# One transformer layer and a quantised feed-forward: the largest normalised value taken from each row's largest and smallest sum, once for all batches

## The chip, the cores and the metric

One NeuronCore of a Trainium2 chip. The metric is the device time of one execution in microseconds; the profile names the engines PE (TensorE, with PEld for its weight loads), DVE (VectorE), ACT (ScalarE), POOL (GpSimd) and SP (SyncE, which issues the DMAs).

## The reference

16 batches. A token mixer on an image of 256 positions gives 256 rows of 256 features; 77 text rows are put behind them, which makes 333 rows. A gated linear attention layer with its feed-forward follows, and then a feed-forward whose input and hidden values are rounded to 8 bits with one scale for the whole tensor:

```python
h = concatenate([tok(x), txt], axis=1)
h = h + attn(_layernorm(h))
xn = _layernorm(h)                       # (h - mean) / sqrt(var + 1e-5), per row
scale = sigmoid(clip) * max(abs(xn)) / 127
xq = clip(round(xn / scale), -128, 127) * scale
...
h = h + ffn(xq)
```

So `max(abs(xn))` over all rows of all batches must be known before the first value can be rounded.

## The kernel before

Rows lie on the 128 partitions in three tiles (128, 128 and 77 rows). The sums `h` of all batches stay on chip in `h2[:, j, t, :]`. Two sets of work buffers and two sets of three PSUM banks alternate between batches; two more banks, MX and MY, serve the mixer.

The layer is cut into named steps, and each engine has a list (`ORDER_PE`, `ORDER_ACT`, `ORDER_DVE`, `ORDER_POOL`, lines 53 to 63) that says in which order it issues its steps in one turn. The function `layers` (line 367) walks the list once for each turn k from -1 to 18; turns 3 to 14 are a loop on the engine. Semaphores alone order the engines among each other; each engine issues strictly in the order of its list. Which batch a step works on in turn k is k minus its stage (`FRONT` -1, `FIRST` 0, `SECOND` 1, `THIRD` 2) and minus the number of `>` behind its name. `extra` hangs one-off work on a (turn, name) pair; it is called when the walk comes to that token, also where the step itself has no batch yet:

```python
                for token in order + ["end"]:
                    name = token.rstrip(">")
                    if isinstance(i, int) and (k, name) in extra:
                        extra[k, name]()
...
                    n = k - STAGE[name] - token.count(">")
                    if isinstance(i, int) and not 0 <= i * 2 + n < B:
                        continue
```

ScalarE has `late_in` at (-1, "xo"), a wait for 14 late constant loads, and `weights_in` at (0, "xn"), a wait for all layer weights. VectorE prepares the 8-bit weights in turn 0 (`row_scales`, `over_rows`, `round_weights`, `keep_up`, `keep_rest`), and TensorE turns them over at (0, "g1") and at the end of turn 0.

Steps that are spoken of below. TensorE: `kv0`, `kv1` (keys and values of the mixer, L558), `q` (L566), `den`, `num` (L572), `U`, `sc0` to `sc2` and `va0` to `va2` (attention), `wo01`, `wo2`, `u2t` (transposes, L603), `w10` to `w15` (first layer feed-forward matmul, six groups, L722), `w2a` to `w2c` (the second, L733), `q0`, `q1`, `k0`, `k1`, `g0`, `g1` (projections, L617), `ktr` (transposes, L653). `k1` writes the bank that `q0` filled and waits until `qt0` on VectorE has read it. ScalarE: `ek0`, `ek1`, `eq` and `xo` (mixer), `ep`, `em` (L898, L902: exponentials that wait for `dec`), `hl0` to `hl5` (L947, read `w10` to `w15`), `hs0` to `hs2` (L954, squares), `hn`, `ktm`, `eg0`, `eg1`, `l2`, `lm0`, `lm1`. VectorE: `ekv0`, `ekv1` (L1103), `tq` (L1112), `scan` (L1147) and `dec` (L1153), `qt0`, `qt1`, `kt0`, `kt1`, `lk0` to `lk2` (L1242), `add` (L1249, writes `h2`), `sta3` (row means and variances of `h2`), `at0` to `at2` (L1196, L1199), `egc`, `og`, `u`, `u2`. GpSimd: `xb` (L1412) and `xh` (L1418), additions of 128 x 768; `hg`; `r0` to `r3`, inverse roots. SyncE waits for `xh` of a batch before it loads text and, behind it, the next `x`.

For the largest value, `zn` (line 1257) normalises a batch's rows into the buffer `zn_out` and saves mean and inverse root; `zmx` (line 1266) reduces them to the largest absolute value, `zmax[:, j]`. After the last turn VectorE reduces `zmax`, and the scales and the rounding follow.

Of the kernel before, what the change touches and what calls it, by code (L numbers as in the profile page):

```python
# [17 lines left out]
T = L + TXT  # L18
TP = 3 * P
D = H * C  # L20
KC = D // P
TILES = 3
TILE = [(0, P), (P, P), (2 * P, TXT)]
# [25 lines left out]
          "w12 w13 w14 w15 hl0 hl1 hl2 hl3 hl4 hl5 lk0 lk1 lk2 hs0 hs1 hs2 w2a w2b w2c add sta3 r3").split()  # L49
THIRD = "zn zmx".split()  # L50
STAGE = {name: n - 1 for n, names in enumerate((FRONT, FIRST, SECOND, THIRD)) for name in names}
LOOPED = (3, 15)
ORDER_PE = (
    "kv0 kv1 U> sc0 q den va0 sc1 num va1 sc2 ut va2 xt ms0 lo ms1 z01 v01 wo2 wo01 q0 q1 v2 h0 u2t k0 w10 w11 w12 w13 w14 "
    "w15 k1 w2a ktr w2b w2c g0 g1 ").split()
ORDER_ACT = (
    "sq0> sq1> lm0> l2>> zl> lm1> X> zab0> zab1> zex> zln> vc> xn2> hl0> hl1> ep> hl2> em> hl3> hs0> hl4> hl5> hs1> hs2> "
    "hn> ktm> eg0> eg1> ek0 ek1 xo eq xn ").split()
ORDER_DVE = (
    "ekv0 ekv1 S at0 zn sta1 at1 tq u at2 rec ow0 ow1 ex y og x1 sta2 u2 scan dec lk0 qt0 lk1 zmx kt0 sta0 kt1 qt1 lk2 nm0 "  # L60
    "add sta3 egc ").split()
ORDER_POOL = (
    "xh> xb> r0> hg> r3> r1 r2 ").split()


def fusion_layer(nc, A, out):
    ctx = ExitStack()
    with ctx:  # L68
        def sb(name, shape, dt=F32):
            return ctx.enter_context(nc.sbuf_tensor(name, shape, dt))  # L70

        def sem(name):
            return ctx.enter_context(nc.semaphore(name))
# [22 lines left out]
        sc = sb("sc", [P, 6])  # L96
# [70 lines left out]
        for s in SLOTS:  # L167
# [844 lines left out]
        def _(dve):  # L1012
# [353 lines left out]
        def _(pool):  # L1366
# [34 lines left out]
            def r1(w, bk, j, q, s):  # L1401
# [94 lines left out]
```

## Time and profile before

| | |
|---|---|
| median of 3 runs | 1021.37 us (1019.77 to 1024.0) |
| profiled execution | 1023.03 us, its span 1021.2 us |
| busy: PE, DVE, ACT, POOL | 899.6, 686.1, 453.4, 291.1 us |
| mean granted TensorE clock | 0.946 |

In the profile a line such as L1147 is the source line of the instruction. In a timeline, each row gives the start in us from the start of the span, the time to the end of the group, engine, line, operation, written tile <- read tiles, shapes, the number of instructions and, in brackets, how long the engine had been idle before and who released it. A granted clock of 1.00 is 2.4 GHz, of 0.50 is 1.2 GHz. One turn takes 47.8 us in the steady part.

### The profile page before, as it was taken

How to read it: one execution, taken by the hardware profiler on the slowest of the kernel's cores; microseconds unless marked ns; L12 is line 12 of the kernel's file. 1: busy time of each engine (PE TensorE's matmuls, PEld its weight loads, DVE VectorE, ACT ScalarE, POOL GpSimd, SP SyncE). 2: the span in 40 equal slices, each digit the busy share in tenths (PEclk: the TensorE clock that was granted, in tenths of full speed). 3: DMA queues.
4: the chain of work that ended last, by engine and by line, in shares of the span. 5: the costliest groups of instructions: out<-in, count | busy, mean ns of one | idle time of the engine just before them, and what ended most of it. 6: DMA issues, size and time to landing. Idle time of an engine off the chain costs nothing. (4 is left out here: it accounts for less than half of the span.)

```text
span 1021.2 us, 14544 instructions
## 1 busy us (share of the span) xinstructions
PE 899.6 (88%) x4846; PEld 637.2 (62%) x4846; DVE 686.1 (67%) x1674; ACT 453.4 (44%) x838; POOL 291.1 (29%) x281
## 2 busy tenths in 40 slices
PE   4789999999999999999999999999989674777494
PEld 3566767677777777676767677777756352334252
DVE  3777677766767676767677766767645325888584
ACT  1234453535444444444353545444433124556690
POOL 2212222212131313212222212131302015994087
PEclk9799999999999999999999999999969676999698
DMA  6500000000000000000000000010000000000023
GB/s 173 152 1 19 6 24 1 25 2 24 0 24 0 24 0 24 0 24 24 0 24 0 24 0 24 0 24 0 3 1 1 1 0 1 0 0 1 12 94 110
DMA packets 18140, 22.04 MB, mean 22 GB/s; under 512 B 2765, under 2 KB 14526, under 8 KB 18110
## 3 DMA queue, kind: packets, MB, share of 16 engines
q1 hardware_dynamic: 18110, 21.66, 7.5%
q8 instruction: 16, 0.26, 0.1%
q14 instruction: 14, 0.11, 0.0%
HBM read 16.20 MB, written 5.46 MB: 21 GB/s over the span
## 5 line engine op out<-in xcount | busy, mean ns | idle before, releaser
L1391 POOL TENSOR_TENSOR arena<-arena,poolc 128x3 f32<-128x3 f32 (+1 forms) x48 | 38.8, 808 | 496.9 <-DVE arena L1098 496.9
L733 PE MATMUL bank<-wts,arena 128*128 128x256 f32 (+1 forms) x576 | 129.5, 379 | 0.7 <-ACT arena L947 0.7
L617 PE MATMUL bank<-arena,wts 128*128 128x333 f32 x384 | 120.0, 448 | 1.5 <-DVE arena L1164 0.8
L722 PE MATMUL bank<-arena,wts 128*128 128x333 f32 x384 | 115.4, 457 | 2.3 <-ACT arena L940 1.2
L733 PEld LDWEIGHTS bank<-wts,arena 128*128 128x128 f32 (+1 forms) x576 | 100.1, 176 | 24.0 <-issue 1.2
L644 PE MATMUL bank<-wts,arena 128*128 128x256 f32 x384 | 96.0, 394 | 8.2 <-DVE arena L1217 8.2
L722 PEld LDWEIGHTS bank<-arena,wts 128*128 128x128 f32 x384 | 73.6, 195 | 44.2 <-ACT arena L940 10.5
L644 PEld LDWEIGHTS bank<-wts,arena 128*128 128x128 f32 x384 | 72.1, 194 | 33.6 <-DVE arena L1217 14.8
L617 PEld LDWEIGHTS bank<-arena,wts 128*128 128x128 f32 x384 | 71.5, 190 | 30.7 <-DVE arena L1164 1.3
L1249 DVE TENSOR_TENSOR h<-bank,arena 128x256 f32 (+3 forms) x48 | 17.3, 416 | 94.7 <-PE bank L733 94.7
L947 ACT ACTIVATE arena<-bank,b1c 128x333 f32<-128x333 f32 x96 | 51.2, 534 | 41.7 <-PE bank L722 41.7
L572 PE MATMUL bank<-wts,arena 128*128 128x256 f32 x256 | 65.0, 400 | 1.7 <-ACT arena L845 1.7
L784 PE MATMUL bank<-wts,wgT 128*128 128x333 bf16 (+1 forms) x192 | 43.6, 333 | 23.4 <-DVE arena L1315 22.4
L990 ACT ACTIVATE wts<-bank,c 128x333 f32<-128x333 f32 x88 | 46.8, 541 | 38.7 <-PE bank L784 37.0
L865 ACT ACTIVATE arena<-bank,cols 128x333 f32<-128x333 f32 x32 | 18.4, 626 | 99.2 <-PE bank L603 99.2
L1315 DVE SCALAR_TENSOR_TENSOR arena<-bank,c,wts 128x333 f32 (+1 forms) x88 | 47.0, 560 | 18.7 <-ACT wts L990 17.6
L1242 DVE SCALAR_TENSOR_TENSOR arena<-arena 128x666 f32<-128x666 f32 x48 | 40.6, 846 | 26.6 <-ACT arena L947 26.6
L572 PEld LDWEIGHTS bank<-wts,arena 128*128 128x128 f32 x256 | 49.9, 199 | 10.9 <-ACT arena L845 2.3
L1116 DVE RECIPROCAL arena<-arena 128x512 f32<-128x512 f32 x16 | 53.4, 3340 | 0.0
L1223 DVE SCALAR_TENSOR_TENSOR arena<-arena,bank 128x256 f32<-128x256 f32 x48 | 20.2, 476 | 49.3 <-PE bank L644 49.3
L1403 POOL TENSOR_TENSOR arena<-arena,poolc 128x6 f32<-128x6 f32 x16 | 21.2, 1325 | 109.5 <-DVE arena L1096 109.5
L954 ACT ACTIVATE arena<-arena 128x666 f32<-128x666 f32 x48 | 36.1, 753 | 35.9 <-DVE arena L1242 35.9
(183 smaller groups left out, 1811.8 us busy)
## 6 DMA issues: line engine op xcount, KB each, us to landing
arena<-in_x SPq DMA_DIRECT2D x32, 256.0 KB, 3.4
out<-wts SPq DMA_DIRECT2D x16, 256.0 KB
wts<-in_W SPq DMA_DIRECT2D x2, 768.0 KB, 9.4
arena<-in_txt SPq DMA_DIRECT2D x16, 77.0 KB
out<-wts SPq DMA_DIRECT2D x16, 77.0 KB
arena<-in_w_down SPq DMA_DIRECT2D x1, 704.0 KB, 8.0
arena<-in_w_gate SPq DMA_DIRECT2D x1, 640.0 KB, 7.4
arena<-in_w_up SPq DMA_DIRECT2D x1, 640.0 KB, 6.8
```

The lines of the kernel that those rows point to most:

```text
L572: last = mm(bank[:, c * L:(c + 1) * L], src[:, st, c * P:(c + 1) * P], ew[:, st, :], start=(st == 0), stop=(st == 1))
L617: last = mm(bk[b][:, 0:T], W[:, k, m * P:(m + 1) * P], w.xn[:, k, 0:T], start=(k == 0), stop=(k == KC - 1))
L644: last = mm(bk[b][:, (t % 2) * D:(t % 2 + 1) * D], a[:, k, t * P:(t + 1) * P], W[:, k, :], start=(k == 0), stop=(k == KC - 1))
L722: last = mm(bk[(m + 2) % 3][:, 0:T], W1[:, k, m * P:(m + 1) * P], w.xn2[:, k, 0:T], start=(k == 0), stop=(k == KC - 1))
L733: last = mm(bk[2 - t][0:n, 0:D], w.hid[:, k, t0:t0 + n], W2[:, k, :], start=(k == 0), stop=(k == MC - 1), skip_group_check=True)
L784: last = mm(bank[rows, 0:T], w_[:, k, a * P:min(FF, (a + 1) * P)], xq[par][b][:, k, 0:T], start=(k == 0), stop=(k == KC - 1))
L947: a_(w.hid[:, m, :], bk[(m + 2) % 3][:, 0:T], ACT.Identity, bias=b1c[:, m:m + 1]).then_inc(hl_ready, 1)
L990: a_(sg[u % 3], PS[2 * (u % 3)][:, 0:T], ACT.Silu, scale=c12[:, 0, a:a + 1]).then_inc(silu_ready, 1)
L1116: v.reciprocal(tq, tq).then_inc(tqr_ready, 1)
L1242: stt(hh, hh, 0.01, hh, ALU.mult, ALU.max).then_inc(lk_ready, 1)
L1315: stt(hidden[:, i, u, :], PS[2 * (u % 3) + 1][:, 0:T], c12[:, 1, a:a + 1], sg[u % 3], ALU.mult, ALU.mult).then_inc(hidn_ready, 1)
L1391: g.tensor_tensor(w.rs[:, 0, 0:n], w.pw[:, 0, 0:n], poolc[:, 0:n], ALU.pow).then_inc(sem_r, 1)
```

## The change

`zn` and `zmx` go, and with them `zn_out` and `zmax`. A new step `zx` reduces the sums of a batch to the largest and the smallest of each row. `sta3` also saves the means, and the GpSimd step `r3` writes its inverse roots straight into `r2`. After the last turn five operations on 128 x 48 values form the largest of (largest - mean) and (mean - smallest), times the inverse root. `sta1` waits for `r3` of two batches before. The order lists of all four engines are rewritten; a list that starts at another step has one `>` more on the steps that now stand in the following turn.

```diff
-THIRD = "zn zmx".split()
+THIRD = "zx".split()
 STAGE = {name: n - 1 for n, names in enumerate((FRONT, FIRST, SECOND, THIRD)) for name in names}
 LOOPED = (3, 15)
 ORDER_PE = (
-    "kv0 kv1 U> sc0 q den va0 sc1 num va1 sc2 ut va2 xt ms0 lo ms1 z01 v01 wo2 wo01 q0 q1 v2 h0 u2t k0 w10 w11 w12 w13 w14 "
-    "w15 k1 w2a ktr w2b w2c g0 g1 ").split()
+    "kv0 kv1 U> sc0 q den va0 sc1 num va1 sc2 ut va2 xt ms0 lo ms1 z01 v01 wo01 wo2 q0 q1 v2 h0 u2t k0 w10 w11 w12 k1 w13 "
+    "g0 w14 w15 g1 w2a w2b w2c ktr ").split()
 ORDER_ACT = (
-    "sq0> sq1> lm0> l2>> zl> lm1> X> zab0> zab1> zex> zln> vc> xn2> hl0> hl1> ep> hl2> em> hl3> hs0> hl4> hl5> hs1> hs2> "
-    "hn> ktm> eg0> eg1> ek0 ek1 xo eq xn ").split()
+    "hl0>> ep>> em>> hl1>> hl2>> hl3>> hl4>> hs0>> hl5>> hs1>> eg0>> hs2>> eg1>> hn>> ktm>> ek0> l2>> ek1> eq> xo> xn> sq0> "
+    "sq1> lm0> zl> lm1> X> zab0> zab1> zex> zln> vc> xn2> ").split()
 ORDER_DVE = (
-    "ekv0 ekv1 S at0 zn sta1 at1 tq u at2 rec ow0 ow1 ex y og x1 sta2 u2 scan dec lk0 qt0 lk1 zmx kt0 sta0 kt1 qt1 lk2 nm0 "
-    "add sta3 egc ").split()
+    "sta3> ekv0 ekv1 S at0 sta1 at1 u tq at2 rec y ow0 ex ow1 og x1 sta2 u2 scan dec qt0 kt0 qt1 lk0 zx sta0 lk1 lk2 nm0 "
+    "kt1 egc add ").split()
 ORDER_POOL = (
-    "xh> xb> r0> hg> r3> r1 r2 ").split()
+    "hg>> r3>> r1> xb> r2> r0> xh> ").split()
...
-            v.memset(zmax[:], 0.0).then_inc(h2_ready, 2)
+            v.memset(hx[:], 0.0).then_inc(h2_ready, 2)
...
+                if not (isinstance(j, int) and j < 2):
+                    dve.wait_ge(r3_ready, j - 1)
                 dve.wait_ge(h1_ready, j + 1)
...
-
-            def zn(w, bk, j, q, s):
-                dve.wait_ge(r3_ready, j + 1)
-                for t in range(TILES):
-                    n = TILE[t][1]
-                    ts_(zn_out[0:n, t, :], h2[0:n, j, t, :], w.mv[0:n, t, 0:1], w.rs[0:n, 0, t:t + 1],
-                        ALU.subtract, ALU.mult)
-                v.tensor_copy(mv2[:, j, :, :], w.mv)
-                v.tensor_copy(r2[:, j, :], w.rs[:, 0, :]).then_inc(z_ready, 1)
-
-            def zmx(w, bk, j, q, s):
-                dve.wait_ge(z_ready, j + 1)
-                v.tensor_reduce(zmax[:, bass.ds(j, 1)], zn_out.rearrange("p a b -> p (a b)"), AX.X, ALU.max,
-                                apply_absolute_value=True).then_inc(zmx_ready, 1)
+                v.tensor_copy(mv2[:, j, :, :], w.mv).then_inc(z_ready, 1)
+
+            def zx(w, bk, j, q, s):
+                dve.wait_ge(h2_ready, j + 3)
+                for dst, op in ((hx, ALU.max), (hm, ALU.min)):
+                    last = v.tensor_reduce(dst[:, bass.ds(j * TILES, TILES)], h2[:, j, :, :], AX.X, op)
+                last.then_inc(hx_ready, 1)
 
...
-            dve.wait_ge(zmx_ready, B)
-            v.tensor_reduce(sc[:, 0:1], zmax[:], AX.X, ALU.max).then_inc(zmax_ready, 1)
+            dve.wait_ge(z_ready, B)
+            dve.wait_ge(hx_ready, B)
+            mean = mv2[:].rearrange("p a b c -> p (a b) c")[:, :, 0]
+            tt(hx[:], hx[:], mean, ALU.subtract)
+            tt(hm[:], mean, hm[:], ALU.subtract).then_inc(zmx_ready, 1)
+            dve.wait_ge(zmx_ready, 1)
+            tt(hx[:], hx[:], hm[:], ALU.max).then_inc(zmx_ready, 1)
+            dve.wait_ge(r3_ready, B)
+            dve.wait_ge(zmx_ready, 2)
+            tt(hx[:], hx[:], r2[:].rearrange("p a b -> p (a b)"), ALU.mult).then_inc(zmx_ready, 1)
+            dve.wait_ge(zmx_ready, 3)
+            v.tensor_reduce(sc[:, 0:1], hx[:], AX.X, ALU.max).then_inc(zmax_ready, 1)
...
-            g.memset(zn_out, 0.0).then_inc(prep_pool, 1)
+            last.then_inc(prep_pool, 1)
...
+            def r3(w, bk, j, q, s):
+                pool.wait_ge(pw3_ready, j + 1)
+                g.tensor_tensor(r2[:, j, :], w.pw[:, 0, :], poolc[:, 0:TILES], ALU.pow).then_inc(r3_ready, 1)
```

## Rows read from the trace of the kernel before

**Rows 1.** Busy time by stretch: length, PE, PEld, DVE, ACT, POOL, clock, DMA share, GB/s.
```profile
90.00:420.00 330.00, 324.99 (x1749) 238.69 (x1748) 235.31 (x633) 149.26 (x296) 74.58 (x70) 1.00 0.05 13
```

**Rows 2.** Timeline, TensorE in one steady turn: start, length, instruction, count.
```profile
432.95 7.00 PE L722 MATMUL bank<-arena,wts 128*128 128x333 f32 x24
...
439.79 1.28 PE L617 MATMUL bank<-arena,wts 128*128 128x333 f32 x4
...
443.49 0.60 PE L653 MATMUL bank<-ident,arena 128*128 128x128 f32 x4
...
449.11 2.40 PE L617 MATMUL bank<-arena,wts 128*128 128x333 f32 x8
...
451.35 1.95 PE L558 MATMUL bank<-arena 65*128 65x128 f32 x16
```

**Rows 3.** Timeline of the same turn: VectorE, GpSimd and ScalarE.
```profile
430.77 3.16 DVE L1147 TENSOR_TENSOR_SCAN arena<-arena 128x333 f32<-128x333 f32 x2
...
433.96 2.15 DVE L1153 TENSOR_TENSOR arena<-arena 128x256 f32<-128x256 f32 x3
...
430.94 2.28 POOL L1418 TENSOR_TENSOR arena<-arena 128x768 f32<-128x768 f32 x1 [1.18 <-DVE arena L1234]
...
434.38 0.54 ACT L947 ACTIVATE arena<-bank,b1c 128x333 f32<-128x333 f32 x1 [1.48 <-PE bank L722]
...
436.36 0.76 ACT L898 ACTIVATE arena<-arena 128x666 f32<-128x666 f32 x1 [0.32 <-DVE arena L1156]
...
437.22 0.51 DVE L1164 TENSOR_TENSOR arena<-bank,arena 128x333 f32<-128x333 f32 x1
...
439.52 0.95 DVE L1268 TENSOR_REDUCE zmax<-arena 128x768 f32 x1
```

**Rows 4.** Timeline, VectorE in turn 0: scan and `dec`.
```profile
52.89 1.59 DVE L1147 TENSOR_TENSOR_SCAN arena<-arena 128x333 f32<-128x333 f32 x2 [1.18 <-ACT arena L894]
...
54.52 0.99 DVE L1153 TENSOR_TENSOR arena<-arena 128x256 f32<-128x256 f32 x3
```

**Rows 5.** Timeline, start of the next steady turn: VectorE and TensorE.
```profile
449.43 1.08 DVE L1249 TENSOR_TENSOR h<-bank,arena 128x256 f32 x3 [5.74 <-PE bank L733]
...
452.46 0.51 DVE L1177 TENSOR_SCALAR arena<-arena 128x666 f32<-128x666 f32 x1 [0.28 <-ACT arena L910]
...
453.76 0.42 DVE L1103 TENSOR_TENSOR arena<-bank,arena 128x256 f32<-128x256 f32 x1 [0.32 <-ACT arena L838]
...
456.25 0.75 DVE L1196 TENSOR_TENSOR arena<-bank,causal 128x256 f32<-128x256 f32 x2
...
457.56 0.66 PE L699 MATMUL bank<-arena 128*64 128x128 f32 x8
```

**Rows 6.** Timeline, start of the kernel: TensorE, ScalarE, VectorE.
```profile
14.26 1.91 PE L566 MATMUL bank<-arena 128*128 128x256 f32 x4
...
15.96 3.47 PE L572 MATMUL bank<-wts,arena 128*128 128x256 f32 x8
...
67.60 0.91 PE L526 MATMUL bank<-identb,arena 128*128 128x128 bf16 x11 [1.45 <-DVE wuT L1068]
...
19.63 0.91 ACT L850 ACTIVATE arena<-arena 128x256 f32<-128x256 f32 x2 [4.75 <-DMA arena<-in_b]
...
21.22 0.69 DVE L1112 SCALAR_TENSOR_TENSOR arena<-arena,bank 128x512 f32<-128x512 f32 x1 [5.88 <-ACT arena L845]
...
37.50 0.74 DVE L1103 TENSOR_TENSOR arena<-bank,arena 128x256 f32<-128x256 f32 x2
```

**Rows 7.** Busy time by stretch, columns as in rows 1.
```profile
39.00:40.00 1.00, 1.00 (x4) 0.82 (x3) 1.00 (x5) 0.00 (x0) 0.00 (x0) 0.50 0.03 12
```

**Rows 8.** Timeline: TensorE in turn 15, and VectorE in the last turn.
```profile
742.42 0.83 PE L699 MATMUL bank<-arena 128*64 128x128 f32 x8 [2.41 <-DVE arena L1196]
...
845.11 1.05 DVE L1261 TENSOR_SCALAR arena<-h,arena 128x256 f32<-128x256 f32 x3 [0.98 <-POOL arena L1391]
```

**Rows 9.** Timeline, SyncE's queue: second load of the next `x`.
```profile
434.94 0.43 SPq L477 DMA_DIRECT2D arena<-in_x  x1
```

More of the change, by code:

```diff
@@ L123, in fusion_layer @@
         zb = sb("zb", [P, B * TILES])
-        zmax = sb("zmax", [P, B])
+        hx = sb("hx", [P, B * TILES])
+        hm = sb("hm", [P, B * TILES])
         hmax = sb("hmax", [P, PAIRS * 2])
@@ L204, in fusion_layer @@
             slots.append(w)
-        zn_out = work([P, TILES, D])
         w_kv = work([C + 1, 2 * C])
@@ L326, in fusion_layer @@
         z_ready = sem("z_ready")
+        hx_ready = sem("hx_ready")
         zmx_ready = sem("zmx_ready")
@@ L1273, in _ @@
                      "egc": egc, "S": S, "ex": ex, "ow0": ow(0), "ow1": ow(1), "og": og, "x1": x1, "sta2": sta2, "u2": u2, "add": add, "sta3": sta3,
-                     "zn": zn, "zmx": zmx}
+                     "zx": zx}
             for c in range(TILES):
@@ L1379, in _ @@
                 g.memset(w.h1[:, 2, :], 0.0)
-                g.memset(w.xn[:, :, T:TP], 0.0)
-            g.memset(zn_out, 0.0).then_inc(prep_pool, 1)
+                last = g.memset(w.xn[:, :, T:TP], 0.0)
+            last.then_inc(prep_pool, 1)
             g.memset(h2[:, :, 2, :], 0.0)
@@ L1421, in _ @@
                           "r2": rsqrt(TILES, pw2_ready, r2_ready), "xb": xb, "xh": xh,
-                          "r3": rsqrt(TILES, pw3_ready, r3_ready)}, ORDER_POOL)
+                          "r3": r3}, ORDER_POOL)
             pool.wait_ge(zi_ready, 2)
```

## The prediction

> **What bounds the kernel.** I read the busy time by stretch first. Through the layer turns TensorE is busy 324.99 of 330 us at the full granted clock of 1.00, while VectorE is busy 235, ScalarE 149 and GpSimd 75 [rows 1]. So in a steady turn only what makes TensorE stand counts, and it stands little: 5.0 us over about 6.9 turns of 47.8 us, 0.7 a turn. VectorE work that is removed there, by itself, buys nothing. I then read the timeline of one steady turn, engine beside engine [rows 2, 3, 5], because every order list is rewritten and the work itself hardly. Last come the places where TensorE does stand: the start [rows 6] and the two turns after the loop [rows 8].
>
> **The change, part by part.**
>
> *Work of `zn`, `zmx` and `zx`.* Out go three subtractions (1.05 us together), a copy and a 0.95 us reduction per batch [rows 3, 8]; in come two reductions over the same 768 elements. The nearest row is `zmx`'s 0.95 [rows 3], so `zx` costs 1.9 us (up to 2.3 if three outputs in place of one add something). VectorE has room: it stands 5.74 us before `add` [rows 5]. Nothing in a steady turn. At the very end the wait for `r3` (0.98), `zn` (1.05) and `zmx` (0.95) give way to 1.9 us of `zx` and four small dependent operations of at most 0.35 each (a third of `zn`'s 1.05), 3.3 against about 3.0 [rows 8, 3]. Taken as 0, bounds -1 and +1.
>
> *The order around `k1`.* Before, TensorE runs `w10` to `w15` from 432.95 to 439.79, 1.14 us each, and then `k1` [rows 2]. Now `k1` stands behind `w12`, that is at 432.95 + 3 x 1.14 = 436.37. It needs `qt0`, which before ran from 437.22 to 437.73 [rows 3]: a stall of 1.4 us, were nothing else moved. But POOL's `xh` and `xb` are moved as well. In the turn shown the two scans take 3.16 us and the three subtractions of `dec` 2.15 while `xh` runs (2.28 us from 430.94) and `xb` behind it [rows 3]; in turn 0, where POOL does nothing then, the same instructions take 1.59 and 0.99 [rows 4]. Now `xb` runs right after `u` (some 16 us earlier) and `xh` only behind `r0`, so scans and `dec` should end 2.7 us earlier, at about 433.6. `ep` then waits only for `hl0` (ends 434.92), takes 0.76, and `qt0` 0.51 [rows 3]: ready at about 436.25 with the hand-overs. Against 436.37 that is just in time; the weight load of `k1` may be held 0 to 0.15 us.
> The page "SBUF — State Buffer" of the Trainium skill, section "Who interferes with whom", says that a VectorE instruction with two SBUF inputs and a GpSimd instruction that reads SBUF exclude each other, the second waiting out the first. The trace agrees: 3.16 us against 1.59 for the scans. By that rule the stall goes; without it the 1.4 us a turn would stay.
>
> *Other steps on TensorE.* `g0` and `g1` move from behind `w2c` to between `w13`, `w14`, `w15`, and `ktr` to the end. The work is the same, and the waits that hold TensorE in a turn (for `og`, for `u2`, for `xn2`) hang on chains that begin and end on TensorE ahead of `w10`; nothing in these chains changes its length (`l2` leaves the gap between `lm0` and `lm1`, but `lm1` waits for the second mean matmul anyway). So no gain.
>
> *The start of a turn.* `add` now comes with only `ktr` (0.60) between the end of `w2c` and `kv0`, where `g0` and `g1` (2.24) stood: 1.64 us later against `kv0` [rows 2, 5]. `egc` (0.51 and its wait of 0.28) and the 0.32 wait for `ek1` no longer lie between `add` and `at0`, and the copy of the means adds 0.1. From `add` to `at0` it was 6.82 us (449.43 to 456.25) and becomes 5.8; `at0` ends 6.26 us after `kv0` starts, and `va0` wants it at 6.21 (457.56 - 451.35) [rows 5]. Between 0 and 0.1 us a turn. Both together, 0 to 0.25 a turn over the 14 turns with `kv0` and `w10`; I take 0.07, +1.0 us (0 to 3.5).
>
> *The start of the kernel.* `late_in` hangs on the token `xo` in turn -1. ScalarE's tokens carry one `>` more now, so `ek0(0)` and `ek1(0)` are issued in turn 0, behind that wait. The late loads are in at 19.63 [rows 6]. Before, the first `q` (14.26) and `den` (15.96 to 19.43) had been done by then and only `xo` and `eq` were left, with `tq` at 21.22. Now from 19.63: `ek0` and `ekv0`, about 0.42 each and 0.1 for hand-overs (0.42 is `ekv`'s row [rows 5]), `q` 1.70, `den` 3.47, `tq` at 25.8: +4.6 us. If TensorE has the fast clock for part of `den`, a microsecond less. ScalarE also waits for all weights (the token `xn` in turn 0) ahead of `hn(0)`; DMA is quiet from 39 on [rows 7], so `hn(0)` starts 2 us later still, but VectorE works on the weight rows and comes to `ekv0(1)` only at 37.50 + 4.6 [rows 6], which covers it. If that cover were gone it would cost up to 2 us. Back comes this: `k1`, `g0` and `g1` of turn 0 no longer stand behind `kt1` and `ktr`, so the turned-over weights reach `keep_up` earlier; 1.45 us of idling stand before the turning of the down weights [rows 6]. I take 1.3 of it (0 to 1.45). Net +3.3 (+2 to +5).
>
> *Turns 15 and 16.* There is no `kv0`, `kv1`, `q` or `den` to cover `add` and `sta3`. Before, `va0` waits for `at0` for 2.41 us in turn 15 [rows 8] and the same in turn 16. `add` comes 1.64 to 1.8 later, less 0.51 for `egc`: +1.2 each. In turn 15 some 0.5 of it comes back, since `zn` no longer stands between `at0` and `at1`; in turn 16 `at1` waits for TensorE, and nothing comes back. +2.0 in all (+1 to +3). `ktm` after `ktr` is also bare there, 0.9 us, but ends before `at0` is ready.
>
> **Sum.** 0 + 1.0 + 3.3 + 2.0 = +6.3. The profiled execution has a span of 1021.2 in 1023.03 us; it would become 1027.5 in 1029.3. The median of the runs is 1021.37, 1.7 under the profiled one: 1027.7.
>
> **Rivals.**
> *The earlier `k1` stalls after all* (the scans stay long, or `ep` comes late). For it: slack is 0.1 us. Against it: the short scans of turn 0 [rows 4]. 14 x 1.4 = 20 more: 1047.
> *The lock moves with the GpSimd steps.* `xh` now runs near 442.7 to 445, where `lk2` is due. By rows 3 it could hold `lk2` 2.28 us; then `hs2` is ready near 446.7, and `w2c`, which needs it, comes at 443.1 + 5.2 = 448.3. The loads of the next `x` also follow `xh`: the second was issued at 434.94 [rows 9], 1.7 us after `xh`'s end, and would be issued at about 446.5 for a `kv0` at 451.4. Hidden unless `xh` slips by more than about 1.5 us; each further microsecond costs 14. At 1 us beyond: 1042.
> The same section of the Trainium skill is what makes this collision possible: by it `xh` and `lk2` can't overlap. With its rule and my times the sum stays as it is.
> *The start is hidden or overtaken.* If the prologue's two parts come out at +1 and the tail at +1, the time is 1023.5, no difference.
> *Faster.* The other side, by one mechanism: with its relief VectorE hands over `og` and `u2` earlier and TensorE's 0.7 us of idling a turn goes. Its place is the wait ahead of `wo01`, its price up to 14 x 0.7 = 10 us, less the 5.3 of start and tail: 1016. It decides only if VectorE is behind in its queue when `lm1` or `r2` arrives; VectorE idles ahead of both, which speaks against it.
>
> **From these to the numbers.** My forecast 0.70, the stalled `k1` 0.06, the moved lock 0.04, the hidden start 0.12, faster 0.08. 0.5% is 5.1 us, about what a measurement of this kernel can tell from no change; the forecast's own range, 1023 to 1032, puts 0.50 above 1026.5 and 0.20 within. So slower 0.60, same 0.32, faster 0.08. The range, 1021.8 to 1033, takes in the bounds of all terms and leaves out `k1`'s stall, the moved lock and the faster case.
>
> **What the new profile would show.** Right: scans of 1.6 us and `dec` of 1.0 in every turn, `qt0` ending before `w12`; a turn of 47.8 to 47.9 us; the first `ek0` at 19.6 and `tq` at 25 to 26; the first full turn starting some 3 us later than before; a wait of about 3.6 us before `va0` in turns 15 and 16. Wrong: idle time ahead of `k1`, `kv0` or `w2c` in each turn, or a turn under 47.6.

## The result

The changed kernel takes 1027.2 us (median of 4 runs, 1026.07 to 1028.32) against 1021.17 us for the kernel before in the same runs; ratio 1.0057, interval 1.004 to 1.0074. The forecast was 1027.7. Over all later runs of the kernel before its median stays between 1020.6 and 1021.8.

In the profiled execution the span is 1025.0 us (before 1021.2), PE is busy for 894.8 us, DVE 662.4, ACT 450.0, POOL 283.1. VectorE lost some 24 us of work and no stretch of the layers got shorter for it.

**Where the time went.** `U` is a matmul step that every turn from 1 to 16 has once, so its start is a good mark. The layers end where the matmul starts that brings the largest value of all partitions together (L790, in the changed kernel L791). Every row of this table, and of the one below, is one profiled execution.

| us | first `U` | turns 1 to 14, each | 14 to 15 | 15 to 16 | 16 to end of layers | end of layers |
|---|---|---|---|---|---|---|
| before | 70.84 | 47.79 | 46.10 | 52.60 | 56.79 | 847.56 |
| after | 73.33 | 47.86 | 46.85 | 53.81 | 58.32 | 854.46 |
| difference | +2.49 | +0.07 (13 times: +0.92) | +0.75 | +1.21 | +1.53 | +6.90 |

The layers are 6.9 us longer and the medians 5.9 to 6.0 apart. The span differs by 3.8 only, because from the end of the layers to the end of the span the profiled execution of before took 173.6 us and that of after 170.5. This part of the code is the same, and it takes 168.9 to 172.2 us in the ten kernels below, so the excess of before's 173.6 is most likely that one execution's.

**The start**, timeline of after, ScalarE, VectorE and TensorE (answers to [rows 6]):

```profile
19.75 0.66 ACT L839 ACTIVATE arena<-bank 128x256 f32<-128x256 f32 x2 [9.12 <-DMA arena<-in_b]
...
39.07 1.02 ACT L859 ACTIVATE arena<-bank,arena 128x256 f32<-128x256 f32 x2 [14.75 <-DMA b1c<-in_b]
...
26.25 0.69 DVE L1113 SCALAR_TENSOR_TENSOR arena<-arena,bank 128x512 f32<-128x512 f32 x1 [5.25 <-PE bank L573]
...
41.26 0.41 DVE L1104 TENSOR_TENSOR arena<-bank,arena 128x256 f32<-128x256 f32 x1
42.67 0.42 DVE L1104 TENSOR_TENSOR arena<-bank,arena 128x256 f32<-128x256 f32 x1 [1.00 <-ACT arena L839]
...
20.73 2.08 PE L567 MATMUL bank<-arena 128*128 128x256 f32 x4 [6.25 <-DVE arena L1104]
...
42.02 1.91 PE L567 MATMUL bank<-arena 128*128 128x256 f32 x4
...
70.10 0.91 PE L527 MATMUL bank<-identb,arena 128*128 128x128 bf16 x11 [1.05 <-DVE wuT L1069]
```

`ek0(0)` is issued at 19.75, behind the late loads; the first `q` at 20.73 in place of 14.26; `tq` at 26.25 in place of 21.22. `hn(0)` (L859) waits for the last weights until 39.07. `ekv` of batch 1 comes in two halves, 41.26 and 42.67, where both stood together at 37.50, with the second `q` between them at 42.02; and the turning of the down weights at 70.10 in place of 67.60.

**A steady turn**, timeline of after: TensorE, VectorE, ScalarE, GpSimd, SyncE (answers to [rows 2, 3, 5, 9]):

```profile
435.94 3.63 PE L723 MATMUL bank<-arena,wts 128*128 128x333 f32 x12
439.41 1.28 PE L618 MATMUL bank<-arena,wts 128*128 128x333 f32 x4
...
453.91 0.60 PE L654 MATMUL bank<-ident,arena 128*128 128x128 f32 x4
454.35 1.95 PE L559 MATMUL bank<-arena 65*128 65x128 f32 x16
...
433.76 1.59 DVE L1150 TENSOR_TENSOR_SCAN arena<-arena 128x333 f32<-128x333 f32 x2
435.38 0.99 DVE L1156 TENSOR_TENSOR arena<-arena 128x256 f32<-128x256 f32 x3
...
438.65 0.51 DVE L1167 TENSOR_TENSOR arena<-bank,arena 128x333 f32<-128x333 f32 x1 [2.06 <-ACT arena L899]
...
445.79 2.01 DVE L1245 SCALAR_TENSOR_TENSOR arena<-arena 128x666 f32<-128x666 f32 x1 [1.05 <-ACT arena L948]
...
454.22 1.08 DVE L1252 TENSOR_TENSOR h<-bank,arena 128x256 f32 x3 [4.33 <-PE bank L734]
...
437.80 0.75 ACT L899 ACTIVATE arena<-arena 128x666 f32<-128x666 f32 x1
...
444.04 1.26 POOL L1397 TENSOR_TENSOR arena<-arena,poolc 128x2 f32<-128x2 f32 x1 [11.29 <-DVE arena L1099]
445.27 1.81 POOL L1428 TENSOR_TENSOR arena<-arena 128x768 f32<-128x768 f32 x1
...
448.13 0.48 SPq L477 DMA_DIRECT2D arena<-in_x  x1
```

The scans take 1.59 us and `dec` 0.99; `qt0` ends at 439.16 and `k1` follows `w12` at 439.41 with no idle time in its brackets. `xh` (L1428, to 447.08) and `lk2` (L1245, from 445.79) now meet: `lk2` takes 2.01 us, where it took 0.84 in the kernel before:

```profile
442.78 0.84 DVE L1242 SCALAR_TENSOR_TENSOR arena<-arena 128x666 f32<-128x666 f32 x1
```

The load of the next `x` is issued at 448.13, 6.2 us before `kv0`, early enough.

**Turns 15 and 16, and the very end**, timeline of after, TensorE and then VectorE (answers to [rows 8]):

```profile
742.33 1.16 PE L663 MATMUL bank<-arena 128*128 128x128 f32 x8 [0.68 <-ACT arena L916]
...
746.92 1.12 PE L700 MATMUL bank<-arena 128*64 128x128 f32 x8 [2.79 <-DVE arena L1199]
...
750.13 0.79 PE L697 MATMUL bank<-arena 128*128 128x128 f32 x2 [0.92 <-DVE arena L1202]
...
796.14 1.16 PE L663 MATMUL bank<-arena 128*128 128x128 f32 x8 [0.68 <-ACT arena L916]
...
800.62 0.74 PE L700 MATMUL bank<-arena 128*64 128x128 f32 x8 [2.68 <-DVE arena L1199]
...
851.87 0.94 DVE L1264 TENSOR_REDUCE hm<-h 128x3 f32<-128x768 f32 x1
```

`U` (L663) stands 0.68 us for `ktm`, where it did not stand before, and `va0` (L700) 2.79 and 2.68 for `at0`, before 2.41. `va1` (L697), which waits for `at1`, stands for less in turn 15, 0.92 us. In the kernel before it was

```profile
745.85 0.80 PE L696 MATMUL bank<-arena 128*128 128x128 f32 x2 [1.45 <-DVE arena L1199]
```

In the end the reduction to three outputs costs 0.94, as much as the one to a single output did [rows 3].

### The profile page after: what moved, and what is told of

It reads as the page before. It is cut to its first block, busy times and chain, and to the rows that moved or that the text cites. A ratio compares the mean times of both kernels' runs of the same rounds, so it can differ in the third digit from the quotient of the medians.

```text
span 1025.0 us, 14531 instructions
## 1 busy us (share of the span) xinstructions
PE 894.8 (87%) x4846; PEld 636.8 (62%) x4846; DVE 662.4 (65%) x1630; ACT 450.0 (44%) x838; POOL 283.1 (28%) x280
## 4 chain that ended last, share of the span: by engine, by line
PE 40%; issue 27%; DVE 15%; POOL 9%; ACT 4%; SPq 3%; DMA 2%; DVEq 1%; POOLq 0%; ACTq 0%
PE bank L734 12%; PE bank L723 11%; PE bank L618 5%; PE bank L785 3%; DVE arena L1087 3%; POOL arena L1422 2%; POOL arena L1409 2%; PE bank L604 2%; POOL arena L1397 1%; DVE arena L1321 1%; POOL wts L1453 1%; DVE arena L1237 1%; DMA b1c<-in_b 1%; ACT arena L941 1%; PE bank L573 1%
## 5 line engine op out<-in xcount | busy, mean ns | idle before, releaser
L1397 POOL TENSOR_TENSOR arena<-arena,poolc 128x2 f32<-128x2 f32 (+1 forms) x32 | 32.2, 1007 | 436.0 <-DVE arena L1099 436.0
L734 PE MATMUL bank<-wts,arena 128*128 128x256 f32 (+1 forms) x576 | 127.0, 379 | 0.7 <-ACT arena L948 0.7
L618 PE MATMUL bank<-arena,wts 128*128 128x333 f32 x384 | 121.7, 446 | 1.5 <-DVE arena L1167 0.8
L723 PE MATMUL bank<-arena,wts 128*128 128x333 f32 x384 | 119.5, 455 | 2.4 <-ACT arena L941 1.2
L1245 DVE SCALAR_TENSOR_TENSOR arena<-arena 128x666 f32<-128x666 f32 x48 | 55.7, 1161 | 27.9 <-ACT arena L948 27.9
L807 PE MATMUL bank<-wdT,wts 128*128 128x256 bf16 (+1 forms) x240 | 36.9, 287 | 12.2 <-DVE wts L1348 12.2
L1418 POOL TENSOR_TENSOR r<-arena,poolc 128x3 f32 (+1 forms) x16 | 13.8, 861 | 108.0 <-DVE arena L1099 108.0
```

Of the source, the lines that this page charges most:

```text
L618: last = mm(bk[b][:, 0:T], W[:, k, m * P:(m + 1) * P], w.xn[:, k, 0:T], start=(k == 0), stop=(k == KC - 1))
L723: last = mm(bk[(m + 2) % 3][:, 0:T], W1[:, k, m * P:(m + 1) * P], w.xn2[:, k, 0:T], start=(k == 0), stop=(k == KC - 1))
L734: last = mm(bk[2 - t][0:n, 0:D], w.hid[:, k, t0:t0 + n], W2[:, k, :], start=(k == 0), stop=(k == MC - 1), skip_group_check=True)
L1245: stt(hh, hh, 0.01, hh, ALU.mult, ALU.max).then_inc(lk_ready, 1)
L1397: g.tensor_tensor(w.rs[:, 0, 0:n], w.pw[:, 0, 0:n], poolc[:, 0:n], ALU.pow).then_inc(sem_r, 1)
```

## The experiments

All ratios are to the kernel before, timed on the same chip beside each. The same marks in all of them:

| kernel | median us | ratio, interval | first `U` | turns 1 to 14, each | 14 to 15 | 15 to 16 | 16 to end of layers |
|---|---|---|---|---|---|---|---|
| both waits moved | 1022.24 | 1.0011 (1.0002 to 1.0021) | 68.34 | 47.86 | 46.85 | 52.95 | 58.33 |
| GpSimd's order back | 1047.22 | 1.0258 (1.0242 to 1.0275) | 73.54 | 49.31 | 48.31 | 52.71 | 56.98 |
| new values, old orders | 1018.98 | 0.9984 (0.9972 to 0.9996) | 71.31 | 47.79 | 46.11 | 50.12 | 56.63 |
| new orders, old values | 1032.51 | 1.011 (1.0093 to 1.0127) | 72.71 | 48.31 | 47.29 | 53.97 | 58.28 |
| late loads' wait moved | 1026.4 | 1.0054 (1.004 to 1.0067) | 72.86 | 47.86 | 46.85 | 52.42 | 58.68 |
| weights' wait moved | 1025.25 | 1.0042 (1.003 to 1.0054) | 72.10 | 47.86 | 46.85 | 52.90 | 58.29 |
| both waits, own statistics | 1016.52 | 0.9954 (0.994 to 0.9967) | 69.20 | 47.79 | 46.84 | 51.59 | 57.84 |
| old orders, first turn changed | 1025.01 | 1.0025 (1.0014 to 1.0035) | 74.44 | 47.92 | 46.10 | 52.33 | 56.60 |
| the same, own statistics | 1017.82 | 0.9958 (0.9944 to 0.9972) | 70.08 | 47.79 | 46.11 | 52.02 | 56.26 |
| both waits, own statistics, `ktr` earlier | 1015.46 | 0.9954 (0.9938 to 0.997) | 68.24 | 47.79 | 46.00 | 50.85 | 55.88 |

In the row of the old orders with the first turn changed, 47.92 is a mean: the first of its 13 turns takes 49.46 us and the others 47.79.

### Which half of the change costs: values or orders

First the new calculation in the order lists of before (`zn` left out, `zx` in the place of `zmx`). Beside what is shown, TensorE's list and the first line of VectorE's go back too:

```diff
-    "hl0>> ep>> em>> hl1>> hl2>> hl3>> hl4>> hs0>> hl5>> hs1>> eg0>> hs2>> eg1>> hn>> ktm>> ek0> l2>> ek1> eq> xo> xn> sq0> "
-    "sq1> lm0> zl> lm1> X> zab0> zab1> zex> zln> vc> xn2> ").split()
+    "sq0> sq1> lm0> l2>> zl> lm1> X> zab0> zab1> zex> zln> vc> xn2> hl0> hl1> ep> hl2> em> hl3> hs0> hl4> hl5> hs1> hs2> "
+    "hn> ktm> eg0> eg1> ek0 ek1 xo eq xn ").split()
...
-    "kt1 egc add ").split()
+    "add sta3 egc ").split()
...
-    "hg>> r3>> r1> xb> r2> r0> xh> ").split()
+    "xh> xb> r0> hg> r3> r1 r2 ").split()
```

Expected:

> Only the new way to the largest value (zx, means saved in sta3, r3 into r2, the five operations at the end), with the four order lists of before (zn taken out, zx in the place of zmx). My theory (VectorE is not what holds TensorE): a turn of 47.79, va0's wait in turns 15 and 16 back at 2.4, the first full turn at 69.05, 1021 within 1. Rival 1, the relief of VectorE shortens a turn by some of TensorE's 0.7 us of idling: 47.1 to 47.6, 1012 to 1018. Rival 2, the new calculation itself costs (two reductions, five operations at the end): 1024 or more.

Measured: 1018.98 us, 2.3 us under before and below what I had expected (1021 within 1). Steady turns are 47.79, the wait of `va0` in turn 15 is 2.41 as before. From the last `add` to the end of the layers it is 5.82 us against 6.18 before. The rest of what the trace shows lies in one place, turn 15 to 16, 50.12 in place of 52.60. The calculation's own part of it is 0.53 us: without `zn` between `at0` and `at1` the wait of `va1` is 0.92 in place of 1.45. For the rest, two other kernels with the same values and nearly the same orders there took 52.33 and 52.02, so it is not the new calculation's. The traces thus show 0.9 us of the 2.3.

Then the opposite: `zn` and `zmx` as before, in the new order lists, `zn` between `at0` and `sta1` (VectorE's list, beside the changed kernel's):

```diff
-    "sta3> ekv0 ekv1 S at0 sta1 at1 u tq at2 rec y ow0 ex ow1 og x1 sta2 u2 scan dec qt0 kt0 qt1 lk0 zx sta0 lk1 lk2 nm0 "
+    "sta3> ekv0 ekv1 S at0 zn sta1 at1 u tq at2 rec y ow0 ex ow1 og x1 sta2 u2 scan dec qt0 kt0 qt1 lk0 zmx sta0 lk1 lk2 nm0 "
```

> Only the new order lists, with the old zn and zmx (zn between at0 and sta1, zmx where zx stands). My theory: all of the changed kernel's losses, and besides zn's 1.15 us between at0 and at1, which has only some 0.6 us of room now that add comes later: va1 waits 0.5 us a turn, a turn of 48.4 us, 1027 + 7 = 1034. Rival, the calculation is no matter in either order: 47.9 a turn and 1027.

Measured: 1032.51 us. VectorE and TensorE in a steady turn of this kernel:

```profile
463.22 1.05 DVE L1261 TENSOR_SCALAR arena<-h,arena 128x256 f32 x3
...
466.80 0.49 PE L696 MATMUL bank<-arena 128*128 128x128 f32 x2 [0.21 <-DVE arena L1199]
```

`zn` and its copies push `at1` back, and `va1` stands for it: it follows `U` by 7.72 and 7.95 us in turn, and by 7.49 and 7.61 in the changed kernel. That is 0.3 of the 0.45 us by which a turn is longer (48.31 against 47.86). So the four kernels are 1021.3 (neither), 1019.0 (values), 1032.5 (orders) and 1027.2 (both). The orders cost 11.2 us with the old values and 8.2 with the new; the new values bring 2.3 with the old orders and 5.3 with the new ones, where without `zn` a turn is 0.45 us shorter.

### Does the move of `xh` and `xb` shorten the scans?

```diff
-    "hg>> r3>> r1> xb> r2> r0> xh> ").split()
+    "hg>> r3>> r1> r2> xh> xb> r0> ").split()
```

> The changed kernel with xh and xb back right behind r2 on GpSimd. My theory (a VectorE instruction with two SBUF inputs waits while GpSimd reads SBUF): scan 3.16 and dec 2.15 us again, qt0 1.3 to 1.5 us later, TensorE idle about 1.4 us ahead of k1 in each of 14 turns, a turn of 49.2 us, 1027 + 19 = 1046. Rival, the scans are short for another reason and the order on GpSimd is no matter: 47.9 a turn, 1027.

Measured: 1047.22 us. TensorE, VectorE, GpSimd and ScalarE in one turn:

```profile
451.17 1.39 PE L618 MATMUL bank<-arena,wts 128*128 128x333 f32 x4 [1.20 <-DVE arena L1167]
...
444.16 3.16 DVE L1150 TENSOR_TENSOR_SCAN arena<-arena 128x333 f32<-128x333 f32 x2
447.35 2.15 DVE L1156 TENSOR_TENSOR arena<-arena 128x256 f32<-128x256 f32 x3
...
444.32 2.29 POOL L1428 TENSOR_TENSOR arena<-arena 128x768 f32<-128x768 f32 x1 [1.17 <-DVE arena L1237]
...
449.75 0.76 ACT L899 ACTIVATE arena<-arena 128x666 f32<-128x666 f32 x1 [1.45 <-DVE arena L1159]
```

With `xh` at the scans' time again, both are long again (3.16 and 2.15), `ep` waits 1.45 us for `dec`, and the earlier `k1` stands. A turn is 49.31, 1.45 more than in the changed kernel, where the prediction's rival had 1.4. GpSimd's list is what makes the early `k1` free.

### The start: which of the two waits?

ScalarE's two one-off waits hang on tokens of its list. First both one turn later:

```diff
-            layers(act, steps, ORDER_ACT, {(-1, "xo"): late_in, (0, "xn"): weights_in})
+            layers(act, steps, ORDER_ACT, {(0, "xo"): late_in, (1, "xn"): weights_in})
```

> The changed kernel with ScalarE's two one-off waits hung one turn later, at (0, xo) and (1, xn), so that the first ek0, ek1 and hn stand ahead of them as they did before. My theory (about 2.5 us of the loss are these waits, less what the earlier k1, g0, g1 of turn 0 give back): the first ek0 at about 12.8 us, eq(0) before 18 (it stands ahead of xo now), tq(0) near 19.5; VectorE's work on the weight rows is then held by its own loads until 32 and ekv(1) comes at 37.4, as before; the first full turn starts at 67.8 (71.54 changed, 69.05 before), the kernel takes 1023.4, 3.8 us less than changed. Rival 1, the waits are hidden behind the loads anyway: first full turn at 71.5 and 1027. Rival 2, the whole loss is at the start: 1020.

Measured: 1022.24 us, 5.0 less than the changed kernel (forecast 3.8); the first `U` comes at 68.34 in place of 73.33. VectorE and TensorE:

```profile
31.93 3.41 DVE L1037 TENSOR_REDUCE gsc<-arena 128x6 f32<-128x1536 f32 x2 [2.36 <-DMA arena<-in_w_down]
...
37.77 2.08 PE L567 MATMUL bank<-arena 128*128 128x256 f32 x4 [5.01 <-DVE arena L1104]
```

VectorE now waits for the weight rows themselves and begins on them at 31.93. In the kernel before it began at 32.13, right behind `nm0`, with no wait for them. The second `q` is back at 37.77 (before 37.97). That the first `U` is 2.50 earlier than before's 70.84 comes in two halves: `den` and `num` of the second batch take 4.24 us in place of 5.21, so that `k1` starts 1.26 earlier, and from `k1` to the turning of the down weights, where `g0` and `g1` now stand ahead of `ktr`, it is 7.17 us in place of 8.40.

Then each alone. The late loads' wait (`(0, "xo")`, the other left at `(0, "xn")`):

> The changed kernel with ScalarE's wait for the late loads moved from turn -1 to turn 0 (ahead of xo), its wait for all weights left where it is (turn 0, ahead of hn(0)). Both moved made the first full turn start at 66.55 instead of 71.54. Theory (the two waits stand one behind the other's back): hn(0) still waits for the last weights, to about 39, and kv1(1) behind it to about 40; q(1) starts near 42 as in the changed kernel, the first full turn at 71 to 71.6, the time is 1026.5 to 1027.2. tq comes near 18.6. Rival (additive, as the prediction costed them: the late wait is the large term): the first full turn starts near 67.5 and the time is about 1023.5.

Measured: 1026.4 us, first full turn at 71.08. ScalarE and VectorE:

```profile
37.39 1.02 ACT L859 ACTIVATE arena<-bank,arena 128x256 f32<-128x256 f32 x2 [17.30 <-DMA b1c<-in_b]
...
38.71 0.42 DVE L1104 TENSOR_TENSOR arena<-bank,arena 128x256 f32<-128x256 f32 x1 [1.66 <-ACT arena L839]
```

The weights' wait (`(-1, "xo")` left, `(1, "xn")`):

> The other one alone: the changed kernel with ScalarE's wait for all weights moved from turn 0 to turn 1, the wait for the late loads left in turn -1. Theory (either wait alone is enough to be late): tq stays near 26.2 and nm0 near 35.5; VectorE then takes 5.7 us over the weight rows, so that ekv(1) still comes at 41.3; only its second half, 42.67 in the changed kernel, comes 0.7 to 1 us earlier. First full turn at 70.5 to 71, time 1026.2 to 1027. Rival (the weights' wait alone is what costs): first full turn near 67, 1023.

Measured: 1025.25 us, first full turn at 70.31, both somewhat under the ranges given. VectorE:

```profile
35.68 3.41 DVE L1037 TENSOR_REDUCE gsc<-arena 128x6 f32<-128x1536 f32 x2
...
41.05 0.74 DVE L1104 TENSOR_TENSOR arena<-bank,arena 128x256 f32<-128x256 f32 x2
```

By the start of the first full turn (its `kv0`, at 71.54 in the changed kernel and 66.55 with both waits moved), one wait moved alone brings 0.5 us, the other 1.2, both together 5.0; by the medians 0.8, 2.0 and 5.0. Seen from the kernel without either, the late loads' wait alone costs 3.8 us and the weights' wait alone 4.5. Each is a cover for the other: without the late loads' wait `hn(0)` still stands for the weights (17.30 us idle) and `kv1`, `ekv` behind it; without the weights' wait VectorE's 5.4 us over the weight rows still begin behind a late `nm0` at 35.68.

### Turns 15 and 16: who is on the path?

The kernel with both waits moved, and `sta3` with statistics buffers of its own, so that it can run behind `og` of the next turn. `sta1` needs no wait for `r3` any more:

```diff
-    "sta3> ekv0 ekv1 S at0 sta1 at1 u tq at2 rec y ow0 ex ow1 og x1 sta2 u2 scan dec qt0 kt0 qt1 lk0 zx sta0 lk1 lk2 nm0 "
+    "ekv0 ekv1 S at0 sta1 at1 u tq at2 rec y ow0 ex ow1 og sta3> x1 sta2 u2 scan dec qt0 kt0 qt1 lk0 zx sta0 lk1 lk2 nm0 "
...
-    "hg>> r3>> r1> xb> r2> r0> xh> ").split()
+    "hg>> r1> xb> r3>> r2> r0> xh> ").split()
...
+        fin = Slot()
+        fin.st, fin.mv = work([P, TILES, 6]), work([P, TILES, 2])
+        fin.pw, fin.carry = work([P, 2, TILES]), work([P, 1])
...
-                stats(w, st3_ready, mv3_ready, pw3_ready, j, [h2[:, j, t, :] for t in range(TILES)])
-                v.tensor_copy(mv2[:, j, :, :], w.mv).then_inc(z_ready, 1)
+                stats(fin, st3_ready, mv3_ready, pw3_ready, j, [h2[:, j, t, :] for t in range(TILES)])
+                v.tensor_copy(mv2[:, j, :, :], fin.mv).then_inc(z_ready, 1)
```

> Both waits moved (the kernel of 1022.24 us), and sta3 with statistics buffers of its own, run behind og of the next turn instead of between add and S. Theory (in turns 15 and 16 the wait of va0 is the chain ktr, ktm, U, S, at0, and sta3 ends only 0.55 us after U in them): the wait ahead of va0 goes from 2.7 or 2.8 to about 2.2, turns stay 47.8, the end of the layers comes 1.1 us earlier (847.5), the time is about 1021. Rival (sta3 on the path with all of its 2.7 us from add): the wait goes to about 0.7, the end of the layers comes some 4 us earlier and TensorE's clock does not fall: 1018 or less.

Measured: 1016.52 us, 5.7 less than with both waits moved alone; the spans of the two profiled executions are 3.6 apart (1015.6 and 1019.2). TensorE in turn 15:

```profile
741.28 0.66 PE L703 MATMUL bank<-arena 128*64 128x128 f32 x8 [2.22 <-DVE arena L1200]
```

The wait ahead of `va0` is 2.22 us, as my theory had it, and not 0.7. The time is the rival's and better, though. The marks show where the theory fell short. Steady turns are 47.79 and no longer 47.86, which is 0.94 over 13 turns. From turn 15 to 16 it is 1.36 less, of which the wait explains 0.57; TensorE was also busy for less, 45.16 us in place of 45.84. From turn 16 on it is 0.49 less: 0.46 by the wait and 0.36 behind the last `add` (5.82 us to the end of the layers in place of 6.18), while TensorE was busy for 0.33 more. From the first `U` to the end of the layers that makes 2.8 us. The first `U` happened to come 0.86 later in this execution, and 1.7 us less lie behind the layers, where nothing was changed. So the traces account for 2.8 of the 5.7 us; the other half stays open.

### The start once more, in the old orders

The new values with the old orders, `eq` ahead of `xo`, and on TensorE in turn 0 alone `g0` and `g1` right behind `k1`:

```diff
-    "hn> ktm> eg0> eg1> ek0 ek1 xo eq xn ").split()
+    "hn> ktm> eg0> eg1> ek0 ek1 eq xo xn ").split()
...
+FIRST_PE = " ".join(ORDER_PE).replace("ktr w2b w2c g0 g1", "w2b w2c g0 g1 ktr").split()
...
-                for token in order + ["end"]:
+                names = FIRST_PE if order is ORDER_PE and k == 0 and isinstance(i, int) else order
+                for token in names + ["end"]:
```

> The new calculation in the old orders (1018.98 us, first full turn at 69.52) with two changes of order in the first turns alone: eq ahead of xo on ScalarE, so that it is not behind the wait for the late loads, and in TensorE's turn 0 g0 and g1 right behind k1, ktr last, as the changed kernel has it. Theory (the 2.5 us that the new orders gave back at the start come from these steps): tq near 18.6, the idling of 0.6 ahead of ktr and part of the 1.45 ahead of the turning of the down weights go, the first full turn starts at 68.2 (67.5 to 68.8) and the time is 1017.7. Rival (they come from VectorE's order in turn 0 or from TensorE's clock in the first den): first full turn at 69.3 or later, no difference from 1019.

Measured: 1025.01 us, 6 us more than without it. Neither theory holds. TensorE, and then busy time by stretch (columns as in [rows 1]):

```profile
69.69 0.91 PE L529 MATMUL bank<-identb,arena 128*128 128x128 bf16 x11 [2.70 <-DVE wuT L1071]
...
71.13 3.51 PE L561 MATMUL bank<-arena 65*128 65x128 f32 x16
74.44 1.91 PE L665 MATMUL bank<-arena 128*128 128x128 f32 x8
```

```profile
72.00:76.00 4.00, 4.00 (x21) 4.00 (x20) 2.22 (x9) 0.77 (x2) 0.00 (x0) 0.50 0.01 2
```

ScalarE's list has `ktm` ahead of `eg0`, `ktm` waits for the `ktr` that I had put last, VectorE's `egc` waits for `eg1`, and the copy of the turned-over up weights stands behind `egc`: 2.70 us of idling where 1.45 had been. Then the granted clock is 0.50 from 72 to 76, and `kv0`, `kv1` take 3.51 us in place of 1.95. The first full turn is 1.6 us later than in the kernel without the change, and 3.2 more are lost from there to the start of turn 2.

The same kernel with `sta3` in buffers of its own, and `egc` moved behind `at1`:

```diff
-    "ekv0 ekv1 S at0 sta1 at1 tq u at2 rec ow0 ow1 ex y og x1 sta2 u2 scan dec lk0 qt0 lk1 zx kt0 sta0 kt1 qt1 lk2 nm0 "
-    "add sta3 egc ").split()
+    "ekv0 ekv1 S at0 sta1 at1 egc> tq u at2 rec ow0 ow1 ex y og sta3> x1 sta2 u2 scan dec lk0 qt0 lk1 zx kt0 sta0 kt1 qt1 lk2 nm0 "
+    "add ").split()
```

> The kernel before it in this list, and sta3 with buffers of its own behind og, egc behind at1 of the next turn. In the old orders S starts 0.3 us after U has ended in turns 15 and 16. Theory: the wait of va0 there goes from 2.41 to about 2.1, end of layers 0.6 us earlier and the same at the very end, where sta3 stands as before: 1017.1, not to be told from the kernel before it. Rival (sta3 is what holds at0): 3 to 4 us less, 1014. A loss would come from x1, if sta3's 2 us do not fit into VectorE's 2.95 us of idling ahead of it: then x1 comes late in each turn and turns are over 47.8.

Measured: 1017.82 us. The copy of the turned-over up weights now comes at the end of turn 0. With `egc` out of the way the idling is 1.05, the clock does not fall, and the first `U` is at 70.08. The wait of `va0` in turn 15 is 2.16, as forecast, and in turns 15 to 16 and 16 to the end only 0.3 us each are gained. The gain over the kernel before it lies at the start and not in `sta3`'s place in turns 15 and 16. That it comes from `egc` fits the order in which the steps wait; `egc` was not moved alone.

### The fastest

```diff
-    "g0 w14 w15 g1 w2a w2b w2c ktr ").split()
+    "g0 w14 w15 g1 w2a w2b ktr w2c ").split()
...
-    "ekv0 ekv1 S at0 sta1 at1 u tq at2 rec y ow0 ex ow1 og sta3> x1 sta2 u2 scan dec qt0 kt0 qt1 lk0 zx sta0 lk1 lk2 nm0 "
-    "kt1 egc add ").split()
+    "ekv0 ekv1 S at0 sta1 at1 u tq at2 rec y ow0 ex ow1 og sta3> x1 sta2 u2 scan dec qt0 kt0 qt1 lk0 sta0 lk1 kt1 lk2 nm0 "
+    "zx egc add ").split()
```

> The fastest so far (1016.52 us: both waits moved, sta3 with buffers of its own, new orders) with ktr ahead of w2c in place of behind it; on VectorE kt1 goes ahead of lk2 and zx behind nm0, so that ktr need not wait. Theory (in turns 15 and 16 U waits 0.68 for ktm, because ktr stands right ahead of it): U waits for nothing, but S then waits for add, which starts 0.3 us after U, so that va0 waits 2.4 in place of 2.22. Net 0.5 a turn in turns 15 and 16, steady turns 47.79 as before; end of the layers 1 us earlier counted from the first turn, 1015.5. Rival: ktr ahead of w2c stalls for kt1 in each turn, 0.2 or more: turns of 48 and 1019 or more.

Measured: 1015.46 us, ratio 0.9954 (0.9938 to 0.997) to before; its interval does not separate it from the 1016.52. TensorE in turn 15:

```profile
739.62 0.66 PE L703 MATMUL bank<-arena 128*64 128x128 f32 x8 [2.43 <-DVE arena L1200]
```

`U` waits no more, `va0` waits 2.43: both as forecast. From turn 14 to 15 it is 0.84 less, and turns 15 and 16 are 0.74 and 1.96 shorter. From the first `U` to the end of the layers that is 3.5 us, where 1 was forecast, while the medians are 1.1 apart; so that the time came out as forecast says nothing for the sum behind it.

## Why the prediction was right

The time, 1027.7, is 0.5 us above what was measured. Term by term, predicted and measured:

- **Work of `zn`, `zmx`, `zx`: 0.** From the last `add` to the end of the layers the trace shows 6.18 us before and 6.19 after. By the orders of before, the new values are worth 2.3 us by the medians, of which the traces show 0.36 at the end and 0.53 ahead of `va1` in turn 15. Right for this kernel.
- **The order around `k1`: no stall.** Right, and the mechanism is shown by the kernel with GpSimd's old order. One detail was wrong, with no price: `qt0` ended a quarter of a microsecond ahead of `k1`, and not at the last moment.
- **Start of a turn: +1.0 for 14 turns.** Measured +0.92 over 13. The place is shown as well. Two turns of after, `at0` of the first on VectorE and `va0` of both on TensorE:

```profile
459.87 0.75 DVE L1199 TENSOR_TENSOR arena<-bank,causal 128x256 f32<-128x256 f32 x2
```

```profile
460.67 0.66 PE L700 MATMUL bank<-arena 128*64 128x128 f32 x8
...
508.47 0.66 PE L700 MATMUL bank<-arena 128*64 128x128 f32 x8
```

  `U` starts at 456.13 and 504.05 in them, so `va0` follows 4.54 us behind it in the one and 4.42 in the other; turns alternate between 47.92 and 47.80. With `sta3` out of `at0`'s way all turns are 47.79.
- **Start of the kernel: +3.3.** Measured +2.49. `tq` came 5.03 us later (predicted 4.6), `hn(0)` at 39.07 as forecast, and 1.23 us came back at the turning of the weights in place of 1.3 (`k1` of turn 0 stands 3.73 us later, the turning only 2.50, 70.10 for 67.60 in [rows 6]). What was too high is the loss up to `nm0`: it came 3.48 us later and not 4.6, since `h0(0)` found the fast clock and took 1.97 us in place of 3.52. What I called the cover (VectorE's work on the weight rows) was 0.3 to 1 us short: `ekv`'s second half waited 1.00 us for `ek1`. So the chain was told rightly, but as a sum of a large and a hidden term. The experiments show two waits in parallel: to take one away brings 0.5 or 1.2 us, to take both away 5.0. The weights' wait, which I had hidden behind VectorE and priced at up to 2 us bare, costs 4.5 when it stands alone.
- **Turns 15 and 16: +2.0.** Measured +3.49, and this is the term that was mis-sized. What I had costed is the standing, and its sum is near: TensorE stands 1.7 us more in all. Its parts are others than forecast. `U` stands 0.68 for `ktm` twice, `va0` 0.38 and 0.27 more, and 0.53 comes back at `va1` in turn 15 (0.5 was forecast, and nothing in turn 16, as it was). What I forecast was 1.2 more ahead of `va0` each time and a wait of about 3.6 there; it was 2.79 and 2.68.

  My account of `ktm` was wrong: I wrote that its wait ends before `at0` is ready and so costs nothing of its own. It does hold `U`, and with it `S` and `at0`.

  The other 1.8 us are matmuls that took longer. Busy time by stretch (columns as in [rows 1]), turn 15 and then turn 16 to the end of the layers, of before and then of after:

```profile
738.17:790.77 52.60, 46.24 (x205) 31.54 (x205) 27.93 (x80) 18.82 (x36) 7.76 (x7) 0.81 0.00 1
790.77:847.56 56.79, 35.06 (x147) 23.71 (x147) 21.11 (x68) 11.80 (x20) 4.38 (x4) 0.74 0.00 0
```

```profile
742.33:796.14 53.81, 46.80 (x204) 31.86 (x205) 26.61 (x77) 18.60 (x37) 7.28 (x7) 0.81 0.00 1
796.14:854.46 58.32, 36.32 (x146) 24.54 (x147) 21.82 (x69) 10.88 (x18) 4.38 (x4) 0.72 0.00 0
```

  TensorE is busy for 0.56 us more in turn 15 and for 1.26 more from turn 16 on, where the mean granted clock is 0.72 in place of 0.74; in turn 15 it is 0.81 in both. I took what TensorE does behind a stall as unchanged. What sets the length of the slow stretches was not found. The kernel with GpSimd's old order has TensorE's list and the waits of the changed kernel from turn 16 on, and TensorE was busy there for 34.97 us only:

```profile
815.65:872.63 56.98, 34.97 (x146) 23.65 (x147) 21.77 (x69) 10.88 (x18) 4.38 (x4) 0.74 0.00 0
```

  The other five kernels with the new lists and `sta3` where the change puts it, the changed one among them, took 58.28 to 58.68 us from turn 16 on, the three with the old lists and `sta3` as before 56.60 to 56.79.

The sum hid this: +6.3 predicted, +6.9 measured in the layers, the start 0.8 too high and the tail 1.5 too low. Two errors of opposite sign made the half microsecond; that it is so small is luck.

**The rivals.** The stalled `k1` did not come, and its price was right (49.31 a turn, 1047.22 us, where 1047 was given). The moved lock came and was hidden: `xh` ran at 445.27, `lk2` took 2.01 us, `w2c` and `kv0` waited for nothing. The page "SBUF — State Buffer" of the Trainium skill, section "Who interferes with whom", says that a VectorE instruction with two SBUF inputs and a GpSimd instruction that reads SBUF shut each other out; the trace agrees, with 2.01 us for `lk2` where it is 0.84 alone, and 3.16 against 1.59 for the scans. The faster case did not come. The view of waits, TensorE, twelve turns of 120 to 700 us, after:

```profile
PE bank L645 <- DVE arena L1220: 6.1, 12, 0.5
```

And before:

```profile
PE bank L644 <- DVE arena L1217: 4.3, 12, 0.4
```

So `wo01` stands 0.15 us longer a turn for `og`, where the faster case wanted less. That is not what makes the turn longer: the kernel with statistics of its own has 6.2 there and turns of 47.79. Whether `og` could come earlier at all was not tried.

## What to carry to other kernels

Two waits that stand side by side hide each other. Taking one away (here 0.5 or 1.2 us of the start) says nothing about the pair (5.0 us); it takes the kernel with both away to see it. Work that the bound engine never waits for is worth nothing where it lies, but it costs time where it stands ahead of a hand-over with no slack: `zn` was worth nothing a turn in the old orders and 0.45 us in the new ones, and `sta3` ahead of `at0` cost 0.07 us in each steady turn and more in the last two. Where a stall on TensorE grows from one that the clock had already answered (2.4 us here), cost the matmuls behind it at both clock levels, and not the stall alone.

## What the runs showed of the hardware

- A stall of 2.70 us in the first turns was followed by a granted clock of 0.50 in 72 to 76, and the 16 matmuls behind it took 3.51 us in place of 1.95. Stalls of 1.05 and 1.45 us at the same place were followed by none of that (`kv0`, `kv1` took 1.95).
- The length of the slow stretch in turn 15 is not set by the stall alone. Two kernels with the same orders in turn 15 and the same waits ahead of `va0` and `va1` (2.41 and 0.92 us) took 50.12 and 52.33 us from turn 15 to 16, with TensorE busy for 43.73 and 46.43 us. So one execution can differ from another by 2 us with nothing changed there.
- GpSimd's inverse root of 128 x 2 values took 1.26 us where it started 0.15 us into VectorE's `lk1` (443.89, 0.85 us), and 0.71 in the kernel with the old orders. `xh` took 1.81 us behind nothing and 2.29 where it met the scans.
- A reduction of 128 x 768 to three outputs took 0.94 us, as one to a single output (0.95).
